# Hadamard feed-forward: the two PSUM banks of the wide rows handed over one by one

## What was changed

Each bank of hp gets its own handing over. The transposes, the copies to hT, the rotations and the rounding are made in two halves of four blocks (512 columns), each with a signal of its own, so the counts of `ht_full`, `hT_ready`, `hh_full` and `h_r_ready` double. VectorE's maximum and whole_h still take all 1,024 columns and wait for both halves. `upper` gets a wait for x_qT that `gate` has already made. The order of the calls in each engine's loop stays the same.

```diff
+        half_blocks = lambda i: range(i * FT // 2, (i + 1) * FT // 2)
+        half_cols = lambda i: slice(i * FH // 2, (i + 1) * FH // 2)
...
             def upper(n):
                 if inside(n):
+                    pe.wait_ge(s["x_qT_ready"], n + 1)
                     wait_past(pe, s["h0_ready"], n)
                     project(n, up, w_up, "u_full")
 
             def transpose_h(n):
                 if inside(n):
                     pe.wait_ge(s["h3_ready"], n + 1)
-                    wait_past(pe, s["h_r_ready"], n)
-                    for j in range(FT):
-                        ins = nc.tensor.transpose(hp[:, j * P:(j + 1) * P], h3[:, n % 2, j * P:(j + 1) * P], shared["ident"][:, :])
-                    ins.then_inc(s["ht_full"], 1)
+                    for i in range(2):
+                        wait_past(pe, s["h_r_ready"], 2 * n - 1 + i)
+                        for j in half_blocks(i):
+                            ins = nc.tensor.transpose(hp[:, j * P:(j + 1) * P], h3[:, n % 2, j * P:(j + 1) * P], shared["ident"][:, :])
+                        ins.then_inc(s["ht_full"], 1)
 
             def rotate_h(n):
                 if inside(n):
-                    pe.wait_ge(s["hT_ready"], n + 1)
-                    for j in range(FT):
-                        ins = nc.tensor.matmul(hp[:, j * P:(j + 1) * P], hT[:, n % 2, j, :], had[:, 0, 0:P], start=True, stop=True)
-                    ins.then_inc(s["hh_full"], 1)
+                    for i in range(2):
+                        pe.wait_ge(s["hT_ready"], 2 * n + 1 + i)
+                        for j in half_blocks(i):
+                            ins = nc.tensor.matmul(hp[:, j * P:(j + 1) * P], hT[:, n % 2, j, :], had[:, 0, 0:P], start=True, stop=True)
+                        ins.then_inc(s["hh_full"], 1)
...
             def keep_hT(n):
                 if inside(n):
-                    act.wait_ge(s["ht_full"], n + 1)
-                    wait_past(act, s["hh_full"], n - 1)
-                    nc.scalar.copy(hT[:, n % 2, :, :].rearrange("p j n -> p (j n)"), hp[:, :]).then_inc(s["hT_ready"], 1)
+                    wait_past(act, s["hh_full"], 2 * n - 2)
+                    for i in range(2):
+                        act.wait_ge(s["ht_full"], 2 * n + 1 + i)
+                        nc.scalar.copy(hT[:, n % 2, i * FT // 2:(i + 1) * FT // 2, :].rearrange("p j n -> p (j n)"), hp[:, half_cols(i)])\
+                            .then_inc(s["hT_ready"], 1)
 
             def round_h(n):
                 if inside(n):
                     act.wait_ge(s["hs_ready"], n + 1)
-                    nc.scalar.activation(h_r[:, :], hp[:, :], ACT.Identity, bias=rounds[:, 0:1], scale=htok[:, n, 2:3])\
-                        .then_inc(s["h_r_ready"], 1)
+                    for i in range(2):
+                        nc.scalar.activation(h_r[:, half_cols(i)], hp[:, half_cols(i)], ACT.Identity, bias=rounds[:, 0:1],
+                                             scale=htok[:, n, 2:3]).then_inc(s["h_r_ready"], 1)
 
             def whole_h(n):
                 if inside(n):
-                    act.wait_ge(s["h_r_ready"], n + 1)
+                    act.wait_ge(s["h_r_ready"], 2 * n + 2)
                     wait_past(act, s["hq_full"], n - 1)
...
-                    wait_past(pool, s["ht_full"], n - 1)
+                    wait_past(pool, s["ht_full"], 2 * n - 2)
...
             def scale_h(n):
                 if inside(n):
-                    dve.wait_ge(s["hh_full"], n + 1)
+                    dve.wait_ge(s["hh_full"], 2 * n + 2)
```

## The computation

```python
def act_quant(x):
    scale = 127.0 / jnp.clip(jnp.max(jnp.abs(x), axis=-1, keepdims=True), EPS)
    q = jnp.clip(jnp.round(x * scale), -128.0, 127.0) / scale
    return x + jax.lax.stop_gradient(q - x)
...
def h_bitlinear(x, w):
    xq = act_quant(fwht(x))          # fwht: normalized Walsh-Hadamard transform of the last axis
    wq = weight_quant(w)             # -1, 0, 1 times a scale
    return jnp.einsum('bsh,oh->bso', xq, wq)
gate = h_bitlinear(hidden_states, w_gate)     # 256 -> 1024
up = h_bitlinear(hidden_states, w_up)         # 256 -> 1024
return h_bitlinear(jax.nn.silu(gate) * up, w_down)   # 1024 -> 256
...
x = _layernorm(x + _L0_ffn_ref(x, L0_ffn_w_gate, L0_ffn_w_up, L0_ffn_w_down), axis=-1)
```

## Baseline

| what | value |
|---|---|
| median of 3 runs | 1281.29 us (1280.98 to 1281.37) |
| the profiled execution, its own time | 1276.69 us |
| its span, first to last instruction | 1275.2 us |
| mean granted TensorE clock over the span | 0.947 |
| busy in 790 to 830 us (40 us): PE, DVE, ACT, POOL | 35.80, 31.21, 30.63, 27.84 us |
| granted clock in 790 to 830 us | 1.00 |

### One profiled run, no edit

The page is one execution under the profiler, slowest core; times in us unless marked ns, Lnnn a source line. Parts: engine busy times, 40 slices in busy tenths (PEclk is TensorE's granted clock), DMA queues, the critical chain, the costliest instruction groups (busy, mean ns, idle before and its releaser), DMA issues. The chain is left out here.

```text
span 1275.2 us, 21102 instructions
## 1 busy us (share of the span) xinstructions
PE 1098.3 (86%) x6866; PEld 650.5 (51%) x6866; DVE 864.0 (68%) x1768; ACT 685.3 (54%) x1327; POOL 496.6 (39%) x480
## 2 busy tenths in 40 slices
PE   7999999999969999999998588874888883199986
PEld 3574564664644554554543366652555552145564
DVE  3536536355328999999997477763677775989662
ACT  3424425434648887888786277772344444345442
POOL 2413404314225455454542266652455563212110
PEclk9999999999979999999999699996899996599999
DMA  9200000000000000000000300000000000000000
GB/s 364 88 1 0 0 0 0 0 0 1 1 17 10 11 4 8 5 7 8 4 5 2 140 1 1 1 2 1 1 1 1 2 1 25 16 9 25 25 17 17
DMA packets 10608, 26.21 MB, mean 21 GB/s; under 512 B 1840, under 2 KB 5040, under 8 KB 10032
## 3 DMA queue, kind: packets, MB, share of 16 engines
q1 hardware_dynamic: 10400, 25.12, 5.4%
q10 hardware_dynamic: 144, 0.26, 0.1%
HBM read 23.28 MB, written 2.10 MB: 20 GB/s over the span
## 5 line engine op out<-in xcount | busy, mean ns | idle before, releaser
L899 DVE TENSOR_REDUCE b_nmax<-b_sp 128x2 f32<-128x512 f32 x256 | 168.8, 682 | 23.6 <-PE b_sp L668 22.9
L808 ACT ACTIVATE b_pt<-b_tp 128x512 f32<-128x512 f32 x256 | 139.1, 595 | 30.8 <-PE b_tp L680 30.7
L418 ACT COPY a_rot<-a_proj 64x512 f32<-64x512 f32 x80 | 46.6, 582 | 149.5 <-PE a_proj L315 138.1
L509 DVE TENSOR_TENSOR a_t<-a_proj,a_cosT 128x512 f32<-128x512 f32 x80 | 55.0, 688 | 102.5 <-ACT a_rot L419 102.4
L480 POOL TENSOR_TENSOR a_qr<-a_t 128x512 f32<-128x512 f32 x64 | 81.2, 1270 | 104.7 <-DVE a_t L510 104.7
L315 PE MATMUL a_proj<-a_xT,a_wq 128*128 (+1 forms) x256 | 119.0, 603 | 3.1 <-DVE a_t L509 3.1
L357 PE MATMUL a_accp<-a_wo,a_og 128*128 128x256 f32 x512 | 116.5, 382 | 0.0
L357 PEld LDWEIGHTS a_accp<-a_wo,a_og 128*128 128x128 f32 x512 | 96.2, 190 | 23.6 <-issue 11.6
L865 POOL TENSOR_TENSOR b_lo_part<-b_hi,b_xlo_rows 128x512 f32<-128x512 bf16 x64 | 67.4, 1054 | 101.5 <-ACT b_hi L793 101.5
L1151 POOL TENSOR_TENSOR c_h<-c_h 128x512 f32<-128x512 f32 x64 | 79.7, 1266 | 43.9 <-DVE c_h L1151 42.6
L668 PE MATMUL b_sp<-b_qks 32*128 32x256 bf16 x512 | 83.5, 273 | 8.0 <-DVE b_nmax L899 6.7
(11 more groups left out here) (237 smaller groups left out, 2379.2 us busy)
## 6 DMA issues: line engine op xcount, KB each, us to landing
w_fw<-in_fw SPq DMA_DIRECT2D x1, 3072.0 KB, 18.2
a_wq<-in_wqT SPq DMA_DIRECT2D x4, 512.0 KB, 8.4
a_wo<-in_woT SPq DMA_DIRECT2D x1, 2048.0 KB, 13.4
X<-in_x SPq DMA_DIRECT2D x1, 2048.0 KB, 19.1
b_cs<-in_ctx SPq DMA_DIRECT2D x16, 128.0 KB, 2.1
e_v<-in_ctxT SPq DMA_DIRECT2D x6, 256.0 KB, 2.8
out<-X SPq DMA_DIRECT2D x3, 512.0 KB, 3.0
f_zq_in<-in_zq_in SPq DMA_DIRECT2D x1, 1408.0 KB, 7.3
```

The source lines that it names most:

```text
L808: nc.scalar.activation(pt[:, j % 2, hh, :, :].rearrange("p k n -> p (k n)"), tp[hh % 2][:, :], ACT.Exp, scale=float(DC) ** -0.5).then_inc( ...
L899: nc.vector.tensor_reduce(nmax[:, j % 2, n, :], sp_[n % 2][:, :].rearrange("p (q n) -> p q n", q=QT), AX.X, ALU.max, negate=True).then_inc ...
```

## Measured

The changed kernel takes 1275.86 us (median of 8 executions, 1274.12 to 1279.4) against 1281.38 us (median of 8) for the kernel before: the medians differ by 5.5 us, 0.43%.

What follows compares the result with a forecast made beforehand. A ring, not any one engine, was taken to bound the 8.73 us slot. Removing 0.45 us and adding 0.06 to 0.29 saves about 0.3 us a slot, 5 us over 16 tiles: 1276.4 us, range 1273.0 to 1279.6.

Steps and rivals of the forecast that it cites:

- this ring: Slot of 8.73 us that no engine fills: rounding, subtraction, copy of hT, rotation, transpose_xq, down and gate, silu, next rounding.
- VectorE and GpSimd to be off it: In the slot where the change acts: VectorE and GpSimd keep their places; no time was charged for them.
- The clock too kept its place: In the slot where the change acts: the clock keeps its place; no time was charged for it.
- What is removed in front of the rotation: TensorE's wait for the copy of hT: the rotation needs only half of it, so 0.45 us of idle time goes.
- What is added by the second rounding: On the ring, ahead of the subtraction: up to 0.29 us if the surplus is fixed, 0.06 if it goes with width.
- The prediction's case for a slower kernel: Both split operations pay full fixed parts, plus waits: 0.60 against 0.45 us, 1283.7 us; slower by over 0.2% has chance 0.04.
- the two further waits of TensorE: In the case for a slower kernel: TensorE's two added waits cost 0.03 us each, 0.06 of the 0.60 us.
- What the rounding in halves buys: Transposes starting at half of the rounding: nearly nothing, since TensorE is in rotate_x from 804.81 to 805.94 anyhow.
- The sum: Per slot: 0.45 minus 0.06 to 0.29, so 0.16 to 0.39, about 0.3 us; 16 tiles give 5 us.

## Looking back

### Why the prediction was right, and which of its terms were mis-sized

**The main cause.** The Hadamard stage is bound by one ring through ScalarE and TensorE: rounding of h, subtraction of the constant, transposes of h_q, rotation of h, transposes of x_q, projections, silu, and the next rounding. In the kernel before, the rotation waited for a copy of all 1,024 columns to hT; in the changed one it starts when the first 512 are copied. The step in front of the rotation, counted from the start of the transposes of h_q, shrinks by 0.61 us (1.08 to 0.47 us), and the rounding in two instructions takes 0.24 us more. A slot falls from 8.73 to 8.37 us. Fourteen slots, from the first rounding to the last but one, give 14 x 0.37 = 5.1 us; the stretch ahead of the first rounding gives 0.40 more and the last slot nothing. That is 5.5 us, as measured (1281.38 to 1275.86 us; interval of the ratio 0.9938 to 0.9965). When the rotation alone was made to wait for both copies again, all else as changed, the slot went to 8.86 us and the kernel to 1282.61 us: without the early start nothing of the gain is left.

**What bounds the stage.** The prediction named this ring and took VectorE and GpSimd to be off it. That held: in the kernel before, in the changed one and in three variants, subtraction to transposes of h_q stayed at 1.20 to 1.21 us, rotation to transposes of x_q at 1.88 to 1.89, and from there to the next rounding at 3.31 to 3.32. The clock too kept its place in the full slots (1.00), but not in the last ones, see below.

**What is removed in front of the rotation.** The prediction took 0.45 us, the idle time that the profile of the kernel before lists in front of the matmuls of the rotation. The measured term is 0.61 us. The listed idle time counts from the modelled end of the last transpose of h_q, 0.62 us behind the first one, yet in the changed kernel, without a wait, the matmuls start 0.47 us behind the first one, 0.15 us ahead of that modelled end. The row of the weight loads, with 0.63 us of idle time ended by the same copy, had the better number. The Trainium skill, Perfetto Trace Analysis, section "Tensor Engine Instruction (MATMUL, LD_WEIGHTS)", says that the end of a matmul in the profile is estimated and not observed; these rows agree with it.

**What is added by the second rounding.** The prediction gave it 0.06 to 0.29 us, according to whether the surplus of a rounding over a copy is fixed or goes with the width. It is fixed: 788 ns for each half against 1,218 ns for the whole, 1.46 against 1.22 us for the tile, so 0.24 us, near the upper bound. The kernel before already spoke for this end: the apply, also with scale and bias from memory, took 0.24 us more than a copy of its 256 columns, the rounding 0.21 us more than a copy of 1,024. With the rounding alone made whole again in the changed kernel, the slot fell to 8.12 us and the kernel to 1270.58 us. The prediction's case for a slower kernel also charged the two further waits of TensorE 0.03 us each, without a row for it; the eight transposes of h took 1.04 us with the wait between them against 1.06, and the rotation 2.05 us either way. The Trainium skill, ScalarE: Activation LUTs, section "What ACT_TABLE_LOAD costs", gives 186 ns and 0.833 ns a column for an activation with immediate scale and bias, 93 ns more for each pointer operand, and an overlap of 93 ns back to back; an estimate by it is 0.80 us for a half, 1.23 us for the whole, and 0.28 us added. The trace has 0.79, 1.22 and 0.24: the overlap of the two halves is 0.12 us here, and the measurement decides.

**What the rounding in halves buys.** The prediction said nearly nothing, as TensorE is in the rotation of x until just before. The result was right, the reason only in part: that end too is a modelled one, and with the rounding in halves the transposes of h do start sooner, 0.97 us behind the start of that rotation instead of 1.20. Nothing of this arrives at the rotation: with the rounding whole and the rest in halves, the rotation still started 0.47 us behind the transposes of h_q. In the change the split of the rounding is a pure cost of 0.24 to 0.25 us a slot. Beside whole transposes it might let the copy start sooner; that was not run.

**What was missed.** The prediction did not price the transposes in halves on their own. In the kernel before, the copy followed the subtraction at once, but it also had to wait for the last transpose of h, which is listed as ending 0.02 us behind the subtraction. With copies and rotation alone in halves the slot was 8.31 us (1275.31 us for the kernel), with the transposes added and the rounding whole 8.12 us. The copies can then start while the last transposes run, 1.05 us behind the start of the subtraction instead of 1.22. So, added in this order, the parts are worth 0.42 us (copies and rotation), 0.19 us (transposes) and -0.25 us (rounding).

**The sum.** 0.16 to 0.39 us a slot were predicted, with 0.3 as the middle; 0.37 were measured. Two misses partly cancelled: the idle time taken 0.16 us too small and the cost taken near the middle of bounds whose upper end was the truer. A third helped: 0.3 us were counted for 16 slots, where 0.37 came in 14 and 0.40 ahead of them. That 5 us forecast and 5.5 us measured lie so close is in part luck.

**What is not fully settled.** Undoing the rounding in halves gained 5.3 us over the changed kernel, where 14 slots at 0.24 give 3.4. In the two profiles the slot in front of the last rounding took 7.08 us with the rounding whole and 8.61 us with it in halves, 1.5 us more. Of these 0.24 are the rounding; the rest is the clock. The last rotation of the kernel with the rounding whole, and that of the changed kernel:

```profile
853.86 2.05 PE L1224 MATMUL c_hp<-h_hadamard,c_hT 128*128 128x128 f32 x16
```

```profile
858.68 1.03 PE L1233 MATMUL c_ps_a<-identb,c_h_q 128*128 128x128 bf16 x8 [0.53 <-ACT c_h_q L1307]
...
859.50 2.98 PE L1224 MATMUL c_hp<-h_hadamard,c_hT 128*128 128x128 f32 x16
```

In the first the granted clock was 1.00 (853 to 856 us), in the second 0.66 on average (858 to 863 us), so there the rotation took 0.93 us longer, and the rotation started 0.82 instead of 0.47 us behind the transposes of h_q. Why the clock fell in one and not in the other wasn't tried.

From the first to the last rounding the profiled kernels took 129.6 us (before), 124.5 (changed), 119.5 (rounding whole again), 132.1 (rotation waiting for both copies) and 123.3 (copies and rotation alone in halves): 5.1, 10.0, -2.5 and 6.2 us less than before, against 5.5, 11.0, -1.0 and 6.3 us by the medians of the whole kernel. The order is the same; differences of a microsecond are not explained, and the rest of the program, which no edit touches, moves by more than that from one profile to another: what follows the last rounding took 408.8 to 411.9 us.

### What to carry to other kernels

When a consumer waits for a whole copy that it then works through block by block, hand the copy over in halves, and hand over what feeds the copy in the same halves; but first ask for each split whether anything on the ring starts earlier by it. A split of an activation with scale and bias from memory costs a quarter of a microsecond here, on whatever it stands in front of, and the consumer that it was to release may be held up by other work anyway. Here the rounding should have stayed whole: that kernel took 1270.58 us. Look also for the path that comes next: in the kernel before, ScalarE had x_q ready 0.51 us before TensorE loaded for its transposes (800.72 and 801.23 us), in the changed one only 0.05 us (795.27 and 795.32 us), so a rotation that started still earlier would soon wait there; this is read from the traces and was not tried. Price a wait of TensorE by the distance from start to start against the same pair without a wait, or by the idle time of the weight loads, not by the idle time in front of the matmul.

### What the runs showed of the hardware beyond what was expected

- At the full granted clock, eight transposes of 128 columns in bf16 are listed with 0.62 us, yet the fp32 matmuls behind them start 0.47 us after the first of them where nothing is waited for.
- Two copies of 512 columns take 1.05 us together and one of 1,024 takes 1.01 us, so that split costs 0.04 us; two roundings with scale and bias take 1.46 us against 1.22 us.
- The granted clock in the last slots of the stage, where TensorE waits longer, differs between kernels of nearly the same work: 0.77 (before) and 0.66 (changed) on average in 858 to 863 us, mixtures of its two levels, 1.00 (2.4 GHz) and 0.50 (1.2 GHz). TensorE had idled 2.59 us and 2.16 us ahead of the last transposes of h; these started at 857.1 and 856.9 us, and in 858 to 860 us the clock was 0.50 and 0.53. With the rounding whole it had idled 2.59 us too, and the clock stayed at 1.00 until the last rotation was done.
- This hid the gain of the last slot: the slot ahead of it took 7.68 us before and 7.31 us after, the last one 8.62 and 8.61 us. In the kernel before the slower clock made the way from the transposes of h to the rotation 0.87 us longer and the rotation 0.07; in the changed one it made the way from the transposes of h_q to the rotation 0.35 us longer and the rotation 0.93.
